# Two decay products of a chunked recurrence cut into 64-row products, its gate matrices built on ScalarE, and the first head's keys and queries copied within SBUF

## What was changed

The strips of the first head are copied from the SBUF tiles of the projection, group by group, beside the stores to DRAM, and the mask is loaded at the projection's start. In the recurrence mt and b are each made in two halves of rows: each product takes the 64 rows of two chunks and the 128 columns that belong to them, where it took 128 rows and 256 columns with zeros in them. Their results share PSUM banks with `at`, with waits of their own. The matrices of the gates (gI) are built by eight ScalarE copies for a tile in place of one GpSimd product; the modulation goes from GpSimd into VectorE's normalisation; and the order of some steps within a turn changes.

```diff
 # project: the projection
+    HI, MID, LO = (16 + 16 * n for n in head.of_part)
 ...
+            sp.dma_start(head.mask[:], d["c_mask"].rearrange("a p n -> p a n")).then_inc(head.mask_in, 16)
             gate.load(sp)
             with sp.Fori(0, G) as g:
 ...
                 sp.dma_start(qk_out[0][:, :, cols], hi[:]).then_inc(hi_out, 16)
+                head.load_group(sp, 0, hi, cols, hi_out)
                 sp.wait_ge(ad, A(g, "mid_3"))
+                sp.sem_inc(sheld, 1)
                 sp.dma_start(qk_out[1][:, :, cols], mid[:]).then_inc(mid_out, 16)
+                head.load_group(sp, 1, mid, cols, mid_out)
                 sp.wait_ge(pd, 4 * g + 8)
+                sp.sem_inc(sheld, 1)
                 sp.dma_start(qk_out[2][:, :, cols], lo[:]).then_inc(lo_out, 16)
-            sp.wait_ge(hi_out, 16 * G + 16)
-            sp.wait_ge(mid_out, 16 * G + 16)
-            sp.wait_ge(lo_out, 16 * G + 16)
-            head.load(sp, 0, head.KX, head.QX, head.loaded)
+                head.load_group(sp, 2, lo, cols, lo_out)
+            sp.wait_ge(hi_out, HI * G + 16)
+            sp.wait_ge(mid_out, MID * G + 16)
+            sp.wait_ge(lo_out, LO * G + 16)
+            sp.sem_inc(head.loaded, 12 * 16)
 ...
-                    act.wait_ge(hi_out, 16 * g + 16)
+                    act.wait_ge(hi_out, HI * g + 16)
 ...
 # class FirstHead
+        self.mask, self.mask_in = sb("head_mask", [P, 2, P]), sem("mask_in")
+        self.of_part = [KPARTS.count(p) + QPARTS.count(p) for p in range(3)]
+
+    def load_group(self, sp, p, part, cols, landed):
+
+        for r in range(6):
+            if KPARTS[r] == p:
+                sp.dma_start(self.KX[DH * r:DH * r + DH, cols], part[0:DH, 2, :]).then_inc(landed, 16)
+            if QPARTS[r] == p:
+                sp.dma_start(self.QX[DH * r:DH * r + DH, cols], part[0:DH, 0, :]).then_inc(landed, 16)
 ...
 # attention
-            sp.dma_start(maskf[:], d["c_mask"].rearrange("a p n -> p a n")).then_inc(mask_in, 16)
 ...
 # recurrence
-        atp = ps("atp", [P, 2, 512]); uwp = ps("uwp", [P, 512]); mtp = ps("mtp", [P, 512])
+        atp = ps("atp", [P, 3, 512]); uwp = ps("uwp", [P, 512])
 ...
-        bp, qep = mtp, atp[:, 0, 2 * P:]
+        qep = atp[:, 0, 2 * P:]
+
+        steps_p = atp[:, 1:3, 2 * P:]
 ...
 # GpSimd
-            def gi_of(t, b):
-
-                pool.wait_ge(df, DF(t - 2, "MT"))
-                pool.sem_inc(held, 1)
-                gv = gall[:, bass.ds(t * CT * 2, CT * 2)].rearrange("p (c a o) -> p a c o", c=CT, o=1)
-                nc.gpsimd.tensor_tensor(gI[b][:], id64[:].rearrange("p (a b c) -> p a b c", a=1, b=1)
-                                        .broadcast_to([P, 2, CT, DK]), gv.broadcast_to([P, 2, CT, DK]),
-                                        ALU.mult).then_inc(gi, 1)
 ...
-            def modulate(n):
-                pool.wait_ge(v2, V2(n, "xn"))
-                nc.gpsimd.tensor_tensor(h4[:], xn[:], row(k["cb1"]), ALU.mult).then_inc(o2, 1)
-                pool.wait_ge(o2, O2(n, "hm"))
-                nc.gpsimd.tensor_tensor(h4[:], h4[:], row(k["sb1"]), ALU.add).then_inc(o2, 1)
 
             def residual_and_bias(n):
                 pool.wait_ge(v3, V3(n - 1, "out"))
+                pool.wait_ge(v1, V1(n, "x3"))
 ...
 # ScalarE
+            def gates(t, b):
+
+                act.wait_ge(df, DF(t - 2, "MT"))
+                act.sem_inc(aheld, 1)
+                for a in range(2):
+                    for c in range(CT):
+                        last = nc.scalar.activation(gI[b][:, a, c, :], id64[:], ACT.Copy,
+                                                    scale=gall[:, bass.ds(t * CT * 2 + 2 * c + a, 1)])
+                last.then_inc(gi, 1)
+
             def turn(i, first, second, one, two):
 
+                if second:
+                    gates(2 * i + 2, 0)
                 if one:
                     squares(i - 1)
 ...
                     front_b(2 * i + 1, 1)
                 if second:
+                    gates(2 * i + 3, 1)
                     front_uw(2 * i + 2, 0)
 ...
 # VectorE
                 for j in range(U):
-                    last = nc.vector.tensor_scalar(xn[:, j, :], xt[:, j, :], mv[:, j, 0:1], rs[:, j:j + 1],
-                                                   ALU.subtract, ALU.mult)
+                    last = nc.vector.scalar_tensor_tensor(xn[:, j, :], xt[:, j, :], mv[:, j, 0:1], k["cb1"][:],
+                                                          ALU.subtract, ALU.mult)
                 last.then_inc(v2, 1)
+                dve.wait_ge(v2, V2(n, "xn"))
+                for j in range(U):
+                    last = nc.vector.scalar_tensor_tensor(h4[:, j, :], xn[:, j, :], rs[:, j:j + 1], k["sb1"][:],
+                                                          ALU.mult, ALU.add)
+                last.then_inc(v2, 1)
 ...
                 if two:
                     residual(i - 2)
-                    statistics(i - 2)
                 if first:
-                    t_s(2 * i, 0, 1)
+                    f_at(2 * i + 1, 1)
                 if three:
                     take_turned(i - 3)
                 if first:
-                    f_at(2 * i + 1, 1)
+                    t_s(2 * i, 0, 1)
+                if two:
+                    statistics(i - 2)
 ...
                 if three:
-                    output(i - 3)
+                    scaled_rows(i - 3)
+                if second:
+                    f_at(2 * i + 2, 0)
                 if first:
                     t_s(2 * i + 1, 1, 1)
-                if second:
-                    f_at(2 * i + 2, 0)
+                if three:
+                    output(i - 3)
 ...
 # TensorE
             def f_at(t, b):
 
                 pe.wait_ge(df, DF(t - 1, "QE"))
+                pe.wait_ge(af, AF_(t - 1, "B"))
 ...
             def f_mt(t, b):
                 pe.wait_ge(af, AF_(t, "UW"))
+                pe.wait_ge(df, DF(t, "atm"))
+                pe.sem_inc(theld, 1)
                 for h in range(HB):
                     r = slice(DK * (h % 2), DK * (h % 2) + DK)
-                    o = (h // 2) * 2 * P
-                    last = nc.tensor.matmul(mtp[r, o:o + 2 * P], UW[b][:, h, DK:], KBD[b][:, h, :, :],
-                                            start=True, stop=True)
+                    o = (h // 2) * P
+                    for s in range(2):
+                        own = slice(2 * C * s, 2 * C * s + 2 * C)
+                        last = nc.tensor.matmul(steps_p[r, s, o:o + P], UW[b][own, h, DK:],
+                                                KBD[b][own, h, 2 * s:2 * s + 2, :], start=True, stop=True)
                 last.then_inc(mf, 1)
 ...
-                    o = (h // 2) * 2 * P
-                    last = nc.tensor.matmul(bp[r, o:o + 2 * P], KN[b][:, h, :], UBD[b][:, h, :, :],
-                                            start=True, stop=True)
+                    o = (h // 2) * P
+                    for s in range(2):
+                        own = slice(2 * C * s, 2 * C * s + 2 * C)
+                        last = nc.tensor.matmul(steps_p[r, s, o:o + P], KN[b][own, h, :],
+                                                UBD[b][own, h, 2 * s:2 * s + 2, :], start=True, stop=True)
 ...
                     t_rec(2 * i + 1, 1, 1)
+                if one:
+                    turn_heads(i - 1)
                 if second:
                     f_mt(2 * i + 2, 0)
-                if one:
-                    turn_heads(i - 1)
```

More of the change, by code:

```diff
@@ L267, in parts @@
                     act.wait_ge(vd, V(g, f"r1_{m}"))
-                    act.wait_ge(mid_out, 16 * g + 16)
+                    act.wait_ge(mid_out, MID * g + 16)
                     nc.scalar.activation(mid[:, m, :], r1[:, m, :], ACT.Copy).then_inc(ad, 1)
@@ L288, in _ @@
                     pool.wait_ge(ad, A(g, f"mid_{m}"))
-                    pool.wait_ge(lo_out, 16 * g + 16)
+                    pool.wait_ge(lo_out, LO * g + 16)
                     nc.gpsimd.tensor_tensor(lo[:, m, :], r1[:, m, :], mid[:, m, :], ALU.subtract).then_inc(pd, 1)
@@ L552, in attention @@
         OS = [sb("OS0", [P, 512]), last_rows]
-        maskf = sb("maskf", [P, 2, P]); maskb = sb("maskb", [P, 2, P], BF16)
+        maskf = head.mask; maskb = sb("maskb", [P, 2, P], BF16)
         pm = [sb(f"pm{b}", [P, T, 8]) for b in range(NB)]; nm = sb("nm", [P, T])
@@ L560, in attention @@
         held = sem("pool_held")
-        mask_in, ready = sem("mask_in"), sem("attn_ready")
+        mask_in, ready = head.mask_in, sem("attn_ready")
         loaded = [head.loaded] + [sem(f"qk_loaded{b}") for b in range(1, NB)]
@@ L1825, in recurrence @@
     V1, A1, M1 = Steps("ss", "rr", "on", "x3", back=3), Steps("sq", "ostd", "oT", back=3), Steps("otp", "wo", back=3)
-    V2, A2, O2 = (Steps("stats", "aggr", "rstd", "xn", "amax", "xs", "ri", "qr", "q", back=3), Steps("std", back=3),
-                  Steps("hm", "ha", back=3))
```

(47 more changed lines are left out.)

## The program it belongs to

```python
# layer 0: h = layernorm(x) * (1 + ca) + sa
Q = (h @ Wq + bq).reshape(B, S, 16, 16); K = (h @ Wk + bk).reshape(B, S, 16, 16)
logits = where(causal, einsum('bqhd,bkhd->bhqk', Q, K) * scale, -inf)
attn = softmax(logits)                 # then the gate of each query, @ V, @ Wo
# layer 1, for each chunk of 32 rows and each head (u = T v, w = T kb come from the chunk's inverse T)
def step(S, xs):
    qi, ki, ui, wi, g = xs
    attn = qi @ ki.T * tril_inc
    u_t = ui - wi @ S
    o_i = qi @ S + attn @ u_t
    S_new = g * S + ki.T @ u_t         # = (g I - ki.T wi) S + ki.T ui
    return S_new, o_i
# then rmsnorm per head, @ Wo, residual, h = layernorm(x) * (1 + cb) + sb,
# x_scale = max(abs(h)) / 127, round(h / x_scale) @ weight_q.T * x_scale * weight_scale + bias, residual
```

## Where the time went without the edit

| what | value |
|---|---|
| median of three runs | 3015.98 us |
| profiled execution, its own time | 3019.29 us |
| its span | 3017.5 us |
| TensorE matmul busy | 2653.1 us (88%) |
| VectorE busy | 2272.8 us (75%) |
| ScalarE busy | 1593.9 us (53%) |
| GpSimd busy | 293.7 us (10%) |
| mean granted TensorE clock | 0.924 |
| last VectorE instruction of the projection ends | 204.7 us |
| first SyncE issues of projection groups 4 and 5 | 136.01 and 156.24 us |
| stores of the output in two successive turns of the recurrence | 2901.35 and 2918.61 us |

### One profiled run, no edit

The page is one execution under the profiler, slowest core; times in us unless marked ns, Lnnn a source line. Parts: engine busy times, 40 slices in busy tenths (PEclk is TensorE's granted clock), DMA queues, the critical chain, the costliest instruction groups (busy, mean ns, idle before and its releaser), DMA issues. The chain is left out here.

```text
span 3017.5 us, 92586 instructions
## 1 busy us (share of the span) xinstructions
PE 2653.1 (88%) x35848; PEld 1615.2 (54%) x35848; DVE 2272.8 (75%) x4387; ACT 1593.9 (53%) x2172; POOL 293.7 (10%) x292
## 2 busy tenths in 40 slices
PE   6879999899989998999999978999987787209997
PEld 3322466666655765667556624555545565206774
DVE  3449899789979897999889914556557888685776
ACT  2320677677767776777667773111116776304442
POOL 1246000000000000000000020000000000002333
PEclk9985899999999999999999988999998988659998
DMA  4253011101110111101110001000001232413442
GB/s 138 80 107 73 3 27 28 26 6 27 27 28 5 26 26 28 23 9 27 27 27 6 5 12 58 14 28 14 14 6 29 78 97 88 125 30 108 114 111 65
DMA packets 155981, 133.47 MB, mean 44 GB/s; under 512 B 101762, under 2 KB 133124, under 8 KB 150404
## 3 DMA queue, kind: packets, MB, share of 16 engines
q1 hardware_dynamic: 149892, 124.08, 17.5%
q10 hardware_dynamic: 4224, 4.19, 0.4%
q0 software_dynamic: 1536, 0.40, 0.1%
HBM read 81.56 MB, written 46.66 MB: 42 GB/s over the span
## 5 line engine op out<-in xcount | busy, mean ns | idle before, releaser
L697 DVE TENSOR_REDUCE attn_pm<-attn_MS 128x1 f32<-128x512 f32 (+3 forms) x2304 | 1334.1, 638 | 174.5 <-PE attn_MS L741 147.6
L681 ACT ACTIVATE attn_PT<-attn_ES 128x1024 f32<-128x1024 f32 (+5 forms) x1152 | 1039.1, 951 | 375.8 <-PE attn_ES L776 373.1
L791 PE MATMUL attn_OP<-attn_PT,attn_VH 128*17 128x512 f32 (+3 forms) x4608 | 653.6, 564 | 0.2 <-ACT attn_PT L681 0.2
L741 PE MATMUL attn_MS<-head_KX,head_QX 96*32 96x512 bf16 (+11 forms) x3456 | 395.2, 393 | 5.8 <-DVE attn_pm L697 3.5
L741 PE MATMUL attn_MS<-after_attention,attn_QX 96*32 96x512 bf16 (+8 forms) x2880 | 339.2, 359 | 4.1 <-issue 3.0
L776 PE MATMUL attn_ES<-head_QX,head_KX 99*32 99x512 bf16 (+6 forms) x3456 | 287.6, 369 | 42.0 <-issue 20.9
L741 PE MATMUL attn_MS<-attn_KX,attn_QX 96*32 96x512 bf16 (+7 forms) x2880 | 318.0, 371 | 1.3 <-DVE attn_pm L697 1.1
L776 PE MATMUL attn_ES<-attn_QX,attn_KX 99*32 99x512 bf16 (+9 forms) x2880 | 248.4, 358 | 5.1 <-ACT attn_PT L681 4.4
L776 PE MATMUL attn_ES<-attn_QX,after_attention 99*32 99x512 bf16 (+10 forms) x2880 | 242.2, 359 | 4.6 <-ACT attn_PT L681 4.3
L1180 PE MATMUL l0out_ring<-l0out_w,l0out_sT 128*128 128x512 f32 x512 | 225.0, 592 | 0.0
L741 PEld LDWEIGHTS attn_MS<-head_KX,head_QX 96*32 96x32 bf16 x3456 | 155.1, 97 | 123.8 <-DVE attn_pm L697 60.2
(11 more groups left out here) (289 smaller groups left out, 3495.8 us busy)
## 6 DMA issues: line engine op xcount, KB each, us to landing
vk_beta<-front_vk SPq DMA_DIRECT2D x8, 1024.0 KB, 4.0
kq_transposed<-l0out_w_in SPq DMA_DIRECT2D x8, 1024.0 KB, 4.7
delta_VK<-vk_beta SPq DMA_DIRECT2D x32, 256.0 KB, 2.8
delta_QK<-kq_transposed SPq DMA_DIRECT2D x32, 256.0 KB, 2.9
attn_QX<-qk_parts SPq DMA_DIRECT2D x60, 128.0 KB, 7.4
head_KX<-qk_parts SPq DMA_DIRECT2D x36, 128.0 KB, 6.5
head_QX<-qk_parts SPq DMA_DIRECT2D x36, 128.0 KB, 7.2
after_attention<-attn_out SPq DMA_DIRECT2D x18, 256.0 KB
```

What stands on the lines that cost most here:

```text
L681: nc.scalar.activation(PT[u % NPT][:, 512 - wa:512 + wb], ES[half][:, 512 - wa:512 + wb], ACT.Exp, scale=DH ** -0.5).then_inc(exp_done, 1)
L697: nc.vector.tensor_reduce(pm[r][:, i, c:c + 1], MS[slot][:, 0:w], AX.X, ALU.max).then_inc(max_taken, 1)
L741: last = nc.tensor.matmul(MS[slot][r, 0:seen], QX[b][0:ROWS, i * P + 32 * g:i * P + 32 * g + 32], KX[b][0:ROWS, 512 * c:512 * c + seen], s ...
L791: last = nc.tensor.matmul(OP[32 * j:32 * j + DH + 1, 512 - w:512], VH[b][:, kt, :], PT[(2 * n + half) % NPT][:, o:o + w], start=(kt == 0), ...
```

## Measured

The edit hardly moved the run time (-0.29%).

The kernel takes 3006.95 us (median of 17 runs, 3000.95 to 3015.26) against 3015.84 us for the kernel before on the same chips. The ratio is 0.9971, with a 95% interval of 0.9962 to 0.9981: 8.9 us faster, a little less than half of the 19 us that were forecast. The profiled execution took 3011.19 us, with a span of 3009.0 us.

A forecast was written before the change was run, and what follows sets the result against it. The prediction took transfers to bound the projection's end and TensorE, at work nearly all the time, the recurrence. 3016 us less 10 at the boundary and 9 in the recurrence gave 2997 us, range 2983 to 3010.

The forecast's parts named there:

- The boundary: Between projection and attention: an early mask load and early copies of the first head's strips remove about 10 us of waiting.
- The copies: In the projection: copies of the first head's keys and queries take some 5 us of issue in a 20 us turn.
- The products: In the recurrence: each decay product with half its columns takes 0.66 us, not 1.08; four give back 1.7 us a turn.
- The repeated turn: In the recurrence: 0.4 to 0.9 us of the 1.7 us given back in a turn are kept.
- the main brake: In the recurrence: sixteen gate copies on ScalarE, some 0.3 us each, precede the copy feeding TensorE; 2.4 us each half turn.
- the saving times sixteen turns: In the recurrence: the saving kept per turn holds for sixteen turns, 6 to 14 us in all, 9 in the middle.
- The other side: In the recurrence: gate copies of 0.5 us make ScalarE the bound, 26 us lost, 3030 us; chance of slower 0.08.

## Review

### Why the prediction was right in part

**The outcome.** The kernel became 8.9 us faster (ratio 0.9971), where 19 us were forecast: 10 at the boundary between projection and attention, and 9 in the recurrence. The measured 3006.95 us lie near the upper end of the range of 2983 to 3010. The main cause of the gain has two parts, each shown by a kernel that has it alone: the boundary without its wait for the mask (projection and attention of the change alone: 6.6 us faster) and the recurrence with products over 64 rows (recurrence of the change alone: 4.8 us faster). Alone they add up to 11.4 us; with intervals of about 3 us either way that does not contradict the 8.9 of both together. In the two traces the parts are 6.5 us at the boundary, 3.4 in the recurrence and 1.2 in the work between them, less 2.6 us by which the projection ended later (2.1 of them its later start, which also comes without the change): the 8.5 us of the span.

**The boundary: right mechanism, one term missed.** It was read correctly that transfers held the attention back, and that early copies and an early mask would free it. Both may have been needed: before the change the mask landed at 215.93 us and the last of the first head's twelve loads at 214.99; neither half was tried alone. The step that failed is that the attention was let start as soon as the mask was there. VectorE first casts the mask, and this cast met GpSimd's set of the constant rows: 3.62 us in place of 0.29. So the boundary fell from 12.5 to 6.0 us, not to some 2.5. With GpSimd's sets placed behind the cast it was 2.7 us, which is the 10 us that had been forecast, and the kernel ran at 0.9961 of the time before. Before the change the cast could not meet the set, since it waited until 215.96 us, when the sets were nearly over. The Trainium skill, page "SBUF — State Buffer", section "Who interferes with whom", says that a cast can enter a mode that takes the port pair shared with GpSimd, and that the later of two such instructions blocks for the whole of the other; the trace agrees (3.3 us held off by a set of 3.51 that started 0.04 us earlier).

**The copies: right in outcome, wrong in size.** Some 5 us of issue in a turn of 20 us were forecast; SyncE took about 10 (196.32 to 206.73 us in the last group). It still ended 0.6 us ahead of VectorE, and a group's turn grew only from 20.23 to 20.31 us. The last copy landed at 208.26 us, though, and the attention's first instruction comes 1.37 us behind VectorE's end where it came 0.94 us behind it: 0.4 us of the boundary may be this landing, which was not tried by itself.

**The products: right in size, priced by the wrong thing.** The two decay products (mt and b) were priced by their columns: half the columns, 0.66 us in place of 1.08. But there are twice as many products now, and columns alone give nothing back: with the same products over all 128 rows, everything else unchanged, they took 1.05 to 1.07 us from start to the next product's start and the turn was 18.07 us, longer than the 17.25 of before. What gives the time back is that the two halves of rows run side by side: 0.46 to 0.60 us each, 1.92 us in a turn over the four of them, where 1.7 were forecast. The Trainium skill, page "TensorEngine Tiling (Array Packing)", section "Key Properties", says that the tiles of a divided array work independently of each other; the trace agrees (0.60 against 1.07 us to the next product's start).

**The repeated turn: the size right, the reason partly wrong.** A gain of 0.4 to 0.9 us in a turn was forecast and 0.85 measured (17.25 to 16.40 us); that it came out in this range is partly luck. ScalarE's gate copies were taken as the main brake. They are not: with them gone the turn did not shorten. They also cost 0.25 us each, eight in 2.01 us, not 0.3. The brake is VectorE. In one half of the turn TensorE waits 0.69 us for VectorE's scaled rows of the output, which stand behind the modulation that VectorE took over, the state's step and the head norms; when that chain became 0.38 us longer, the turn became 0.37 us longer. With the modulation given back to GpSimd the turn stayed at 16.44 us, as VectorE then stood idle for another copy of ScalarE's (0.45 us) and its head norms slowed beside GpSimd. In the other half TensorE waits for VectorE's mask product, which mt now needs because they share a bank; this is read from the trace and was not tried by itself. Together 1.07 us of the 1.92 came back.

**The step that failed in the recurrence: the saving times sixteen turns.** The loop repeats a turn of full work; the first turns have no output layers in them, and they became slower. From the recurrence's first product (uw) to the second store of the output it takes 89.5 us instead of 85.6, in the traces with the new recurrence between 87.3 and 89.6 (94.7 with products over 128 rows), in both with the old one 85.5 or 85.6. The ten repeated turns behind that store give 8.5 us, and from the last repeated store to the end 1.2 us are lost again (47.15 to 48.35 us). The sum, 3.9 - 8.5 + 1.2, is -3.4 us: the trace's 305.3 us from the first uw product to the end became 301.9. That is what was forecast as 9.

**Why the first turns lose: seen in part, not settled.** In them TensorE waits 10.2 us more (11.9 against 1.7), and its shorter products give back only some 6 of these. Of the waits, 2.2 us are for tile loads, 3.2 for the mask product that shares its bank with mt, 0.3 net for other work of VectorE's and 0.2 for ScalarE's copy of u and w. This last wait varies: it is 1.6 to 2.3 us in the four other traces that have the gate copies. The largest part, 4.3 us, are pauses for which the profile shows no wait. The pause inside b stands in all six traces with the new recurrence, after the same fifth product, in code that runs for the first time: 1.4 to 1.7 us, and 0.8 where the products over 128 rows run slower. No pause of this kind stands in the repeated turns. Code that arrives too slowly for the shorter products would look like this. The DMA queues of kind `instruction` moved 11 packets from 2725 to 2775 us and none from 2900 to 2950, which fits; but before the change they moved 12 and none, without such pauses, and it was not tried by itself. The clock adds a part: behind the first uw product TensorE stayed at a granted 0.50 (1.2 GHz) for 8.9 us, with waits between its products, where it had been full (2.4 GHz) after 4.6 us; over all traces it is 7.5 to 9.3 us with the new recurrence and 4.4 to 4.6 with the old. Taking the gate copies off ScalarE shortened the stretch by 2.2 us, the modulation on GpSimd by 1.6; neither brought it back.

**The other side.** The strongest way to a slower kernel was gate copies of 0.5 us each that make ScalarE the bound. It did not come, with copies of 0.25 us.

### What to carry to other kernels

When a wait is taken away, look at what the next instruction will now run beside: a cast that once started after GpSimd's sets started with them, and 3.3 of 10 us went back; one wait that orders them gave this back. A product over half of the rows can run beside that over the other half; half of the columns in twice as many products gained nothing here (1.07 against 1.02 us). Count a saving per turn only over turns that have the full work, and follow the chains of the light first turns by themselves. A saving on the bound engine is only worth what the next chain leaves: here 1.92 us of products left 0.85, and a run that lengthens the suspected chain by a known amount names it better than one that shortens it.

### What the runs showed that I had not expected

- A VectorE cast of 128x256 beside a GpSimd set took 3.62 us instead of 0.29. In the last turns a `tensor_scalar` on 128x2 took 1.01 us beside GpSimd's residual instead of 0.16 us.
- VectorE steps with two inputs in SBUF took longer beside a GpSimd product that reads SBUF: the first modulation pair from 0.87 to 1.25 us, the head norms from 0.68 to 1.02 us. So moving work between these two engines gained nothing in either direction (16.40, 16.44 and 16.77 us).
- Issues of the small copies within SBUF hold SyncE longer than those of the loads from DRAM: 0.53 to 0.76 us against 0.42 us each.
- The same program starts its projection at different times: its first store stood at 53.5 to 55.8 us over eight traces, with either projection. Absolute times of two traces can't be compared there, the steps between marks can.
